# The weight maximum and scale on VectorE behind the additions to x, and the output products two by two

### What does this kernel compute?

```python
def _L0_attn_ref(hidden_states, qkv_w, out_w, gate_w, norm_w):
    qkv = jax.nn.silu(hidden_states @ qkv_w.T)
    ...
    def step(kv, blk):
        cq, ck, cv = blk
        scores = jnp.einsum('bhnd,bhmd->bhnm', cq, ck) * diag_decay
        intra = jnp.einsum('bhnm,bhmd->bhnd', scores, cv)
        inter = jnp.einsum('bhnd,bhde->bhne', cq * q_decay, kv)
        kv_next = kv * block_decay + jnp.einsum('bhnd,bhne->bhde', ck * k_decay, cv)
        return (kv_next, intra + inter)
    ...
    xf = xf * jax.lax.rsqrt(jnp.mean(xf * xf, axis=-1, keepdims=True) + EPS)
    normed = norm_w * xf.astype(attn.dtype)
    gate = jax.nn.sigmoid(hidden_states @ gate_w.T)
    return gate * normed @ out_w.T
...
x = x + _L0_attn_ref(_layernorm(x, axis=-1), ...)
```

### Which lines change?

In slot g = 2 `scale` is split: the copy of the bound out of PSUM (`bound`) stays where it was, and the rest goes behind the four additions to x. In slot g = 1 `biggest` goes from behind the masked scores to behind the four additions. On TensorE the calls between the key and value products come in pairs, after the eighth product of each chunk of 12, where one came after the second and one after the eighth.

```diff
--- before.py
+++ after.py
@@ -648,8 +648,9 @@
                                              xs[:, k, t0:t0 + P], w[:, KK:VV + 1, k, :],
                                              start=(n == 0), stop=(n == 3 * KC - 1))
                             n += 1
-                            if between and n % 6 == 2:
-                                between(2 * c + n // 6)
+                            if between and n == 8:
+                                between(2 * c)
+                                between(2 * c + 1)
                 last.then_inc(sem("proj_kv"), 1)
 
             def turned(k, kind):
@@ -831,10 +832,12 @@
                 dve.tensor_reduce(w_max[:, :], w_raw[:, :, :, :].rearrange("p (a j) k n -> p a (j k n)", a=2), AX,
                                   ALU.max, apply_absolute_value=True).then_inc(sem("w_max"), 1)
 
-            def scale(n):
-
+            def bound(n):
                 dve.wait_ge(sem("w_bound"), n + 1)
                 chain(dve.tensor_copy(w_sum[:, :], KVP[:, 3 * P:3 * P + 2]))
+
+            def scale(n):
+
                 apart(dve, sem("apart_dve"))
                 chain(dve.tensor_tensor(w_sum[:, 0:1], w_sum[:, 0:1], w_sum[:, 1:2], ALU.add))
                 chain(dve.tensor_scalar(w_sum[:, 0:1], w_sum[:, 0:1], 1.0 / W_TOP, W_LEAST, ALU.mult, ALU.max))
@@ -857,6 +860,7 @@
             biggest(0)
             for t in FIRST_TILES[:2]:
                 normalise(t)
+            bound(0)
             scale(0)
             for t in FIRST_TILES[2:]:
                 normalise(t)
@@ -890,15 +894,13 @@
                                                            bdec[:, bass.ds(h1, 1)], KVP[:, c_(c)],
                                                            ALU.mult, ALU.add))
                     if has0 and g == 2:
-                        scale(h + 1)
+                        bound(h + 1)
                     dve.sem_inc(sem("kv_ready"), 1)
                     dve.wait_ge(sem("score_ps"), m + 1)
                     dve.tensor_tensor(sc[:, :].rearrange("p (c n) -> p c n", c=CH),
                                       TS[:, :].rearrange("p (c n) -> p c n", c=CH),
                                       dt_tab[:, 0, :].unsqueeze(1).to_broadcast([P, CH, P]), ALU.mult)\
                        .then_inc(sem("masked"), 1)
-                    if has0 and g == 1:
-                        biggest(h + 1)
                 for t in tiles_in(k, VV):
                     normalise(t)
                 if has2:
@@ -910,6 +912,10 @@
                         dve.wait_ge(sem("out_ps"), u + 1)
                         dve.tensor_tensor(x[:, tt, :], OUTP[c % 2][:, :], x[:, tt, :], ALU.add)\
                            .then_inc(sem("acc_done"), 1)
+                if has0 and g == 1:
+                    biggest(h + 1)
+                if has0 and g == 2:
+                    scale(h + 1)
                 if has1:
                     dve.wait_ge(sem("act_g"), m + 1)
                     dve.wait_ge(sem("at_ready"), m + 1)
```

### What did one profiled run look like?

One profiled execution on the slowest core, in us unless ns is written; L12 is line 12 of the kernel. 1 busy time (PEld: TensorE's weight loads), 2 busy tenths in 40 slices (PEclk: granted clock), 3 DMA queues, 4 the chain that ended last, 5 costly groups with the idle time before them and its releaser, 6 DMA issues.

```text
span 3764.8 us, 69427 instructions
## 1 busy us (share of the span) xinstructions
PE 3431.6 (91%) x22236; PEld 2186.6 (58%) x22236; DVE 2128.2 (57%) x3414; ACT 1524.8 (41%) x2674; POOL 1152.8 (31%) x1269
## 2 busy tenths in 40 slices
PE   6799999999999999999999999958679999999976
PEld 5577677677677677767767777646552222222224
DVE  4544454454444544454454454445777777777746
ACT  2322222232223223223222222223417877777864
POOL 2243333233233233233333323312452222222204
PEclk9899999999999999999999999979888999999998
DMA  1200000000000000000000000020000000000001
GB/s 68 75 16 17 26 18 17 26 18 16 27 18 15 28 18 15 28 18 15 28 18 15 22 24 15 16 76 1 1 5 13 13 14 12 11 13 12 13 4 45
DMA packets 33678, 80.16 MB, mean 21 GB/s; under 512 B 6032, under 2 KB 11856, under 8 KB 29104
## 3 DMA queue, kind: packets, MB, share of 16 engines
q1 hardware_dynamic: 33008, 77.00, 6.4%
q10 hardware_dynamic: 576, 2.10, 0.1%
HBM read 60.99 MB, written 8.39 MB: 18 GB/s over the span
## 4 chain that ended last, share of the span: by engine, by line
PE 73%; DVE 8%; issue 8%; ACT 6%; POOL 2%; DVEq 1%; DMA 1%; ACTq 1%; SPq 0%; POOLq 0%
PE psum L632 18%; PE psum L647 15%; PE psum L707 8%; PE psum L402 6%; PE psum L1542 5%; PE psum L1503 5%; ACT pp L1582 4%; PE psum L727 3%; PE psum L688 3%; PE psum L729 3%; PE psum L1474 2%; DVE kvs L889 2%; PE psum L693 2%; PE psum L677 1%; DVE x L911 1%
## 5 line engine op out<-in xcount | busy, mean ns | idle before, releaser
L1624 DVE TENSOR_REDUCE m<-psum 128x1 f32<-128x1024 f32 x512 | 602.5, 1220 | 197.7 <-PE psum L1476 197.6
L795 ACT ACTIVATE kvt<-psum,w_down 128x512 f32<-128x512 f32 x256 | 175.9, 687 | 1088.3 <-PE psum L647 1088.3
L1582 ACT ACTIVATE pp<-psum 128x512 f32<-128x512 f32 x1024 | 557.4, 598 | 145.4 <-PE psum L1542 129.7
L918 DVE SCALAR_TENSOR_TENSOR y<-gate,at 128x512 f32<-128x512 f32 x128 | 169.7, 1326 | 618.7 <-ACT at L813 618.7
L911 DVE TENSOR_TENSOR x<-psum,x 128x512 f32<-128x512 f32 x512 | 344.5, 688 | 170.0 <-PE psum L707 168.3
L1542 PE MATMUL psum<-qst,kst 98*128 98x512 bf16 x1024 | 354.4, 389 | 36.9 <-ACT pp L1582 19.9
L953 POOL TENSOR_TENSOR w_lo<-w_raw,w_hi 128x512 f16<-128x512 f32 x131 | 168.1, 1294 | 701.6 <-ACT w_hi L763 701.6
L647 PE MATMUL psum<-w_hi,xa_hi 128*128 128x256 f16 x2048 | 352.0, 274 | 0.0
L1542 PEld LDWEIGHTS psum<-qst,kst 98*128 98x128 bf16 x1024 | 88.3, 96 | 412.1 <-ACT pp L1582 399.7
L707 PE MATMUL psum<-ow_hi,y_hi 128*128 128x512 f32 x512 | 247.5, 483 | 78.9 <-DVE x L911 74.8
L647 PE MATMUL psum<-w_lo,xa_hi 128*128 128x256 f16 x2048 | 309.8, 274 | 0.0
(11 more groups left out here) (251 smaller groups left out, 6113.5 us busy)
## 6 DMA issues: line engine op xcount, KB each, us to landing
w_raw<-in_w_heads SPq DMA_DIRECT2D x33, 1024.0 KB, 4.7
ow_raw<-in_ow_heads SPq DMA_DIRECT2D x32, 256.0 KB, 2.6
qup<-qst SPq DMA_DIRECT2D x64, 128.0 KB, 2.2
x<-in_x SPq DMA_DIRECT2D x4, 1024.0 KB, 14.1
dt_tab<-in_decay SPq DMA_DIRECT2D x32, 128.0 KB, 2.0
x_kept<-x SPq DMA_DIRECT2D x1, 4096.0 KB, 16.3
x_in<-x_kept SPq DMA_DIRECT2D x4, 1024.0 KB, 9.1
out_x<-x SPq DMA_DIRECT2D x2, 2048.0 KB, 7.3
```

The lines of the kernel that those rows point to most:

```text
L795: act.activation(kvt[:, r, 2 * half:2 * half + 2, :, :], PKV[half].rearrange("p (c a n) -> p c a n", c=2, a=2), ACT.Silu, scale=w_down[:, ...
L918: dve.scalar_tensor_tensor(y1[:, :], gate[:, :], 1.0, at[:, :], ALU.add, ALU.mult)\
L1582: act.activation(pp[:, 4 * (st % 2) + i, :], ST[i % 2][:, :], ACT.Exp, scale=0.25)\
L1624: dve.tensor_reduce(m1[:, i // TB, i % TB:i % TB + 1], SB[i % 2].rearrange("p h n -> p (h n)"), AX, ALU.max).then_inc(sem("max_read"), 1)
```

### How long did it take before?

| | |
|---|---|
| median of 3 runs | 3766.49 us (3766.27 to 3766.68) |
| the profiled execution's own time | 3766.7 us |
| its span | 3764.8 us |
| mean granted TensorE clock | 0.972 of full speed |
| TensorE matmul busy | 3431.6 us, 91% |
| VectorE busy | 2128.2 us, 57% |
| TensorE idle ahead of the first product of an output chunk (line 707), until an addition to x (line 911) had ended | 74.8 us |

### What happened to the run time?

Change in run time: -2.5%.

| | before | after |
|---|---|---|
| median | 3766.59 us (3766.27 to 3769.56, 4 runs) | 3671.31 us (3670.93 to 3672.09, 4 runs) |
| span of the profiled execution | 3764.8 us | 3669.1 us |
| mean granted TensorE clock | 0.972 | 0.969 |
| TensorE matmul busy | 3431.6 us, 91% | 3416.0 us, 93% |
| VectorE busy | 2128.2 us, 57% | 2156.3 us, 59% |

The kernel became faster: ratio 0.9746, with an interval of 0.9729 to 0.9762, or 95.3 us by the medians. From the first query product to the last, the linear attention went from 2295.0 to 2199.8 us, 95.2 us less, so the whole difference lies in it.

What follows compares the result with a forecast made beforehand. The prediction took TensorE to bound the linear attention. It summed 1.96 + 1.15 = 3.11 us a head, 96 us over 31 heads, plus 9 us from pairing: 3766.5 - 96 - 9 = 3661.5 us, predicted as 3661, range 3648 to 3676 us.

Steps and rivals of the forecast that it cites:

- That TensorE sets the time and VectorE's order makes it wait: Linear attention, slot g = 0: TensorE busy for all of 17.06 us, VectorE 7.78; maximum or scale ahead of additions delays TensorE.
- The 1.96 us of slot g = 1 in 31 heads: Slot g = 1, 19.02 us: its excess of 1.96 us goes when the weight maximum moves behind the additions.
- The third chunk finds its bank free: Slot g = 1: TensorE reaches the third output chunk more than 1 us behind the end of the first addition.
- The room behind the additions: Slot g = 1: VectorE waits 4.72 us for ScalarE behind the additions in any case, so moved work fits there.
- The scale of some 4 us later costs nothing: GpSimd gets the scale some 4 us later, but the next head's weights are needed only a slot and a half on.
- The 1.15 us of slot g = 2: Slot g = 2, 18.21 us: its excess of 1.15 us goes when the small scale operations move behind the additions.
- The saving by pairs, 9 us: Pairing halves f16/fp32r changes: 0.05 us each, two fewer in some 126 slots, up to 13 us, counted as 9.
- The sum: Whole kernel: 3766.5 us less 96 for the waits and 9 for pairing gives 3661.5 us.

### Why was the prediction right, and which of its terms were off?

**The main cause.** The 95.3 us came from TensorE's waits for a PSUM bank: the third output chunk of a slot needs the bank of the first, and VectorE came to the addition that frees it only after the weight maximum (slot g = 1) or the scale (slot g = 2). That idle time fell from 74.8 to 1.0 us. The waits cost more than their idle time, because the products behind a wait also took longer, 0.97 instead of 0.70 us for the three of a chunk: the two moves took away 62 waits with 73.1 us, and at 0.27 us for each wait these products come to 17 us more, together an estimate of 90 us. With the two moves alone, the output chunks placed one by one as before, the kernel took 3675.0 us, so the moves brought 91.8 us: 61.3 us with the maximum moved alone (3705.4 us), and 30.4 us more with the scale.

**That TensorE sets the time and VectorE's order makes it wait: right.** In slots g = 0 and g = 3 of the kernel before, TensorE was busy for 17.06 of 17.06 us. VectorE was busy for only 57% of the span, and a maximum of 2.28 us cost TensorE 1.96 us in slot g = 1, because of what waited behind it.

**The 1.96 us of slot g = 1 in 31 heads: right.** The prediction counted what this slot had above a slot of g = 0 in the 31 heads that have additions in it. That is 60.8 us, and the maximum moved alone brought 61.3.

**The third chunk finds its bank free: right.** The prediction had the first addition of slot g = 1 start 9.14 us behind the start of the slot, and the third chunk come more than 1 us after the end of that addition. It started at 9.14 us, and the chunk came 1.2 us after its end, at 11.02 us.

**The room behind the additions: right.** VectorE waited 4.72 us there for ScalarE; with the maximum behind the additions it waited 2.53 us, and the slot did not grow. With the maximum done twice there the slot was still 17.02 us.

**The scale of some 4 us later costs nothing: right.** GpSimd's wait for the scale grew from 132.7 to 279.8 us over the kernel, about 4.6 us for a head, while TensorE's wait for the weights that it prepares stayed at 8.8 us, one wait at the start.

**The 1.15 us of slot g = 2: too large.** The prediction took all that this slot had above a slot of g = 0 for the wait. After the change 0.23 us of it are left (17.25 against 17.02 us): in this slot TensorE also makes the sum of the maximum, two small products that the chain of waits shows with 0.12 us, and the state products behind them take 0.78 instead of 0.67 us. So 0.92 us were to be had, where the prediction took 1.15. Measured over the kernel, moving the scale brought 30.4 us, where 31 times 1.15 are 35.7: the term was 5 us too large.

**The saving by pairs, 9 us: too large.** The prediction took the difference between three output products (0.70 us) and three query products (0.65 us) for the price of changing between f16 and fp32r. Six output products in a run take 1.39 us, so the difference belongs to each fp32r product (0.23 against 0.216 us) and pairing does not take it away. Slots without a wait became shorter by 0.03 to 0.04 us, from 17.06 to 17.02 or 17.03, which is 4 to 5 us over some 126 slots; with the moves in place, pairing brought 3.7 us, 5 us less than predicted. It can do more where the waits are still there: with the pairing alone the kernel took 3722.4 us, 44.4 us less than before, since the chunk comes 0.65 us later to its bank. The moves remove the same waits, so the two gains do not add up.

**The sum.** The predicted 3661 us is 10 us below the measured 3671.3. The scale brought 5.3 us less than its term and the pairing 5.3 us less than its own, the maximum 0.5 us more: that accounts for it. Both misses went the same way, and the range, which reached up to 3676 us, held them.

### What carries over to other kernels?

When one engine sets the time, look at which instruction of another engine frees the buffer it waits for next, and at what stands ahead of that one in program order; work whose outcome is needed only later goes behind it, into a wait that is there in any case. Neither of the two easy measures of such a gain is exact. The idle time alone said too little (73 us of waits for a gain of 91.8), because the products behind a wait took longer too; the difference between two stretches said too much (96 us), because one of them held other work. The pieces of the chain show both. Two remedies for the same wait do not add up: here 91.8 and 44.4 us alone, and 95.3 together.

### What did the runs show of the hardware that was not expected?

A stop of TensorE cost more than the wait. With the pairing alone, the third chunk in slot g = 2 found its bank held for 0.02 us, and the six products behind that took 1.66 us instead of 1.40, 0.26 us more; behind a wait of 1.0 us in slot g = 1 they took 1.66 us too. In the kernel before, three products took 0.97 instead of 0.70 us behind a wait of 1.7 us. So the extra was the same, 0.26 to 0.27 us, behind a short wait and a long one.

With the maximum done twice behind the additions, VectorE's scaling of the keys took 6.98 us in the first head, where it took 1.50 us in the changed kernel, because it began 0.23 us after GpSimd's zeroing of x, which took 6.92 us; it ended 0.29 us after the zeroing. The Trainium skill, in "SBUF — State Buffer", section "Who interferes with whom", says that GpSimd and a VectorE operation that uses the pair of ports they share block each other for a whole instruction, and that the order of issue decides which one waits. The trace agrees: the scaling waited for the whole of the zeroing. In the changed kernel the product of queries and decay began 0.04 us ahead of the zeroing and took 0.68 us, as in slot g = 1 of a later head (0.69 us).

In that run TensorE stood still for the 5.36 us in which it waited for the scaling. Its granted clock was 0.50 behind that, and 1.00 again from 198 us on; six state products took 1.63 instead of 0.92 us in between. The lower clock cost 2.5 us on top of the wait.
